# Layer normalisation after attention without a rotated channel basis: mean and mean square from one group of matmuls, spread by DMA

### What does this kernel compute?

```python
# x: (32 images, 32, 32, 128 channels); two residual layers, each behind a group norm _gn
x = x + _L0_conv_ref(_gn(x), accumulators)          # log of a product of exponentials, for each position
x = x + _L1_conv_ref(_gn(x), ...)                   # below

x = local_feat.reshape(B, T * N, C)                 # 32 x 1024 x 128
nf = x / max(sqrt(sum(x * x, -1)), 1e-12)
A = softmax(5.0 * (einsum('bnc,cd,bmd->bnm', nf, adj_w, nf)), -1)
h = einsum('bmc,dc->bmd', x, affine_w) + affine_b
h = einsum('bnm,bmc->bnc', A, h)
mu = mean(h, -1); var = mean(square(h - mu), -1)
h = (h - mu) / sqrt(var + 1e-5) * ln_g + ln_b       # the part that the change is about
h = where(h >= 0, h, 0.01 * h)
```

### What was edited?

`H` becomes the plain centring matrix (1 - 1/C on the diagonal, -1/C elsewhere), and `b1`, which is added to the values, gets a constant `KAPPA = LN_EPS**0.5`. One group of matmuls over the pair (output, its square) gives mean and mean square; VectorE forms the inverse root and mean times inverse root; both rows go to DRAM and come back as broadcasts, into `fac_of(n)` and `NU`. GpSimd multiplies and subtracts, ScalarE applies `ln_g` and `ln_b`, VectorE the leaky part. The `rows` matmul with `Bm` is gone. Six images instead of five are put away, and come back at b = 10 instead of 9; the token squares, norms and some roots move to other steps. The path for unbounded logits, which isn't taken here, changes too and is left out.

```diff
+KAPPA = LN_EPS**0.5
+PAIR_ROOM = (5, 1, 2)
-AWAY = 5
-BACK = 9
+AWAY = 6
+BACK = 10
...
             def load_rq(b, e):
                 n = 2 * b + e
-                sp.wait_ge(q_steps, 3 * (n + 1))
-                sp.dma_start(factor_rows[n, :].rearrange("(q n) -> q n", q=Q), qys[e][0:P:32, :]).then_inc(q_kept, 16)
+                sp.wait_ge(q_steps, 4 * (n + 1))
+                sp.dma_start(factor_rows[n, :, :].rearrange("t (q n) -> q t n", q=Q), qms[e][0:P:32, :, :])\
+                    .then_inc(q_kept, 16)
                 sp.wait_ge(q_kept, 16 * (n + 1))
-                sp.dma_start(fac_of(n), factor_rows[n:n + 1, :].broadcast_to([P, HW])).then_inc(rq_loaded[e], 16)
+                if n >= 2:
+                    sp.wait_ge(output_centred, n - 1)
+                else:
+                    sp.wait_ge(stat_steps, 5 * NS)
+                sp.dma_start(fac_of(n), factor_rows[n, 1:2, :].broadcast_to([P, HW])).then_inc(rq_loaded[e], 16)
+                sp.dma_start(NU[:, e, :], factor_rows[n, 0:1, :].broadcast_to([P, HW])).then_inc(rq_loaded[e], 16)
...
             def scale_output(b, e):
                 n = 2 * b + e
-                pool.wait_ge(rq_loaded[e], 16 * (b + 1))
-                pool.tensor_tensor(fac_of(n), out_of(n), fac_of(n), ALU.mult).then_inc(output_scaled, 1)
+                pool.wait_ge(rq_loaded[e], 32 * (b + 1))
+                pool.tensor_tensor(fac_of(n), out_of(n), fac_of(n), ALU.mult).then_inc(output_weighted, 1)
+                pool.wait_ge(output_weighted, n + 1)
+                pool.tensor_tensor(fac_of(n), fac_of(n), NU[:, e, :], ALU.subtract).then_inc(output_centred, 1)
...
-            def shift_rows(b, e):
+            def affine(b, e):
                 n = 2 * b + e
-                act.wait_ge(y_made, n + 1)
-                act.activation(out_of(n), (W1, W0)[e], ACT.Identity, bias=lb01[:, :], scale=SLOPE).then_inc(y_shifted, 1)
+                act.wait_ge(output_centred, n + 1)
+                act.activation(out_of(n), fac_of(n), ACT.Identity, bias=lbc[:, :], scale=gcol[:, :]).then_inc(affine_done, 1)
...
@@ ScalarE, opening and loop
                 tokens_upper(0)
+                token_squares(2)
                 norm_roots(1)
...
-                            if b + 2 < B:
-                                token_squares(b + 2)
-                        if k == 7 and b + 2 < B:
+                        if k == 8 and b + 2 < B:
                             norm_roots(b + 2)
-                        if k == 7 and 1 <= b <= B:
+                        if k == 8 and 1 <= b <= B:
                             deviation_roots(b - 1, 1)
...
+                        if k == 10 and b + 3 < B:
+                            token_squares(b + 3)
...
@@ VectorE
+                dve.wait_ge(q_steps, 4 * n + 3)
+                dve.tensor_tensor(qms[e][:, 0, :], w[:, 0:QH], y, ALU.mult).then_inc(q_steps, 1)
 
             def leaky(b, e):
                 n = 2 * b + e
-                dve.wait_ge(y_shifted, n + 1)
-                dve.scalar_tensor_tensor(out=out_of(n), in0=(W1, W0)[e], scalar=lbc[:, :], in1=out_of(n), op0=ALU.add,
+                dve.wait_ge(affine_done, n + 1)
+                dve.scalar_tensor_tensor(out=out_of(n), in0=out_of(n), scalar=SLOPE, in1=out_of(n), op0=ALU.mult,
                                          op1=ALU.max).then_inc(leaky_done, 1)
...
@@ VectorE's loop: clamp and tokens from k == 6 to 7, inverse_deviations(b - 1, 1) from 7 to 8, inverse_norms from 8 to 9
...
@@ TensorE
-            def deviations_into(w, squares):
+            def moments_into(w, pair):
                 for q in range(Q):
-                    last = pe.matmul(w[32 * q:32 * q + 32, 0:QH], Dm[:, :], squares[:, q * QH:(q + 1) * QH],
+                    last = pe.matmul(w[32 * q:32 * q + 32, 0:2 * QH], Dm[:, :], pair[:, :, q * QH:(q + 1) * QH],
                                      start=True, stop=True)
...
-            def rows(b, e):
-                n = 2 * b + e
-                pe.wait_ge(output_scaled, n + 1)
-                if e == 0:
-                    pe.wait_ge(q_steps, 3 * (n + 1) + 1)
-                elif b + 2 < B:
-                    pe.wait_ge(uTl_ready, 2 * (b + 2) + 2)
-                pe.matmul((W1, W0)[e], Bm[:, :], fac_of(n), start=True, stop=True).then_inc(y_made, 1)
...
-                        if k == 0 and b >= 2:
-                            rows(b - 2, 1)
...
-                            deviations(b - 1, 0)
-                        if k == 6 and b + 2 < B:
+                            moments(b - 1, 0)
+                        if k == 7 and b + 2 < B:
                             norms(b + 2)
                         if k == 7 and 1 <= b <= B:
-                            deviations(b - 1, 1)
+                            moments(b - 1, 1)
...
-                        if k == 13 and 1 <= b <= B:
-                            rows(b - 1, 0)
```

More of the change, by code:

```diff
@@ L46 @@
 LAG = 4
-PAIRS = 3
-AWAY = 5
-BACK = 9
+PAIR_ROOM = (5, 1, 2)
+PAIRS = len(PAIR_ROOM)
+AWAY = 6
+BACK = 10
 CAST = (3, 7, 11, 14)
@@ L72, in build @@
         b1 = sb("b1", [P, C])
-        Bm = sb("Bm", [P, C])
         Dm = sb("Dm", [P, 32])
@@ L78, in build @@
         lbc = sb("lbc", [P, 1])
-        lb01 = sb("lb01", [P, 1])
+        gcol = sb("gcol", [P, 1])
         gsum = sb("gsum", [P, B])
@@ L99, in build @@
         bB = sb("bB", [P, P], c=tmp)
-        gB = sb("gB", [P, C], c=tmp)
         squares = sb("squares", [P, C], c=tmp)
@@ L110, in build @@
         l1 = ExitStack()
-        OpF = sb("OpF", [P, 2, HW], c=l1)
+        general_room = ExitStack()
+        OpF = sb("OpF", [P, 2, HW], c=general_room)
+        general_room.close()
+        NU = sb("NU", [P, 2, HW], c=l1)
         ZB = sb("ZB", [P, NPOS], c=l1)
@@ L133, in build @@
         ZT = [ZB[:, :], room[0]]
-        pairs = [OpF[:, :, :]] + [r.rearrange("p (t c) -> p t c", t=2) for r in room[1:PAIRS]]
+        pairs = [room[i].rearrange("p (t c) -> p t c", t=2) for i in PAIR_ROOM]
         hf = room[3].rearrange("p (e c) -> p e c", e=2)
-        qys = [qy[:, :], room[4][:, 0:QH]]
+        qms = [room[4][:, 2 * QH * e:2 * QH * (e + 1)].rearrange("p (t c) -> p t c", t=2) for e in (0, 1)]
+        qa = room[4][:, 4 * QH:5 * QH]
         Op, F = OpF[:, 0, :], OpF[:, 1, :]
+        ga, gy = SQ[:, 0:HW], SQ[:, HW:2 * HW]
         GT = OpF[:, :, :].rearrange("p t c -> p (t c)")
@@ L201, in build @@
         rq_loaded = [sem(f"rq_loaded{e}") for e in (0, 1)]
-        output_scaled = sem("output_scaled")
-        y_made = sem("y_made")
-        y_shifted = sem("y_shifted")
+        output_weighted = sem("output_weighted")
+        output_centred = sem("output_centred")
+        affine_done = sem("affine_done")
         leaky_done = sem("leaky_done")
@@ L212, in build @@
         g_dma = sem("g_dma")
-        NCONST = 12
+        NCONST = 9
         block = ctx.enter_context(nc.Block())
@@ L240, in build @@
         GD_PREP, GA_PREP, GP_PREP = 18, 3, 5
-        GD_FIN, GA_FIN, GP_FIN = 9, 2, 2
+        GD_FIN, GA_FIN, GP_FIN = 10, 2, 2
         GD = GD_PREP + TT * GD_TILE + 2 * GD_FIN
@@ L244, in build @@
         GPE = GP_PREP + TT * GP_TILE + 2 * GP_FIN
-        GM = 16 * (Q + 2 * (Q + 1))
+        GM = 16 * (Q + 2)
         @block.sync
@@ L250, in _ @@
             sp.dma_start(aff_sb[:, :], aff_w).then_inc(params_loaded, 16)
-            sp.dma_start(gB[:, :], ln_g.rearrange("(o c) -> o c", o=1).broadcast_to([P, C])).then_inc(params_loaded, 16)
-            for t, v in ((bcol, aff_b), (lbc, ln_b)):
+            for t, v in ((bcol, aff_b), (lbc, ln_b), (gcol, ln_g)):
                 sp.dma_start(t[:, :], v.rearrange("(c o) -> c o", o=1)).then_inc(params_loaded, 16)
@@ L315, in general @@
                         at = GD_PREP + TT * GD_TILE + e * GD_FIN
[L316 to L320, removed]
+                        sp.wait_ge(g_dve, b * GD + (at + GD_FIN))
                         sp.dma_start(out[bass.ds(b, 1), :, half(e)].rearrange("o c n -> (o c) n"),
@@ L333, in _ @@
         def _(pool):
-            a = float(C) ** -0.5
-            kappa = a * a / (1 - a)
-            last = [[0, P]]
             n = 0
-            for t, v in ((ident, 0.0), (same_group, 1.0), (ones, 1.0), (H, -kappa), (mask, 1.0), (Dm, 1.0 / C)):
+            for t, v in ((ident, 0.0), (same_group, 1.0), (ones, 1.0), (H, -1.0 / C), (Dm, 1.0 / C)):
                 pool.memset(t[:, :], v).then_inc(consts_made, 1)
@@ L348, in _ @@
             select(ident[:, :], 1.0, 0, [[-1, P]]).then_inc(consts_made, 1)
-            select(H[:, :], 1.0 - kappa, 0, [[-1, P]]).then_inc(consts_made, 1)
+            select(H[:, :], 1.0 - 1.0 / C, 0, [[-1, P]]).then_inc(consts_made, 1)
             select(groups, 0.0, 0, [[-GC, G], [0, GC]], op=ALU.is_ge).then_inc(consts_made, 1)
-            select(mask[:, :], 0.0, 1 - P, [[0, 1]]).then_inc(consts_made, 1)
-            select(Dm[:, :], LN_EPS, 1 - P, [[0, 32]]).then_inc(consts_made, 1)
-            n += 5
+            n += 3
```

(111 more changed lines are left out.)

9 lines of the change are left out of this document (1 added, 8 removed).

### What does the profiler show before the change?

How to read it: one execution, slowest core, us unless ns; L and a number is a source line. 1 busy time by engine, 2 the same in 40 slices (tenths; PEclk the granted TensorE clock), 3 DMA queues, 4 the chain that set the end, 5 groups by cost and what they waited for, 6 DMA issues and landing times.

```text
span 1209.7 us, 21024 instructions
## 1 busy us (share of the span) xinstructions
PE 1106.2 (91%) x7516; PEld 813.5 (67%) x7516; DVE 874.0 (72%) x1512; ACT 933.0 (77%) x1805; POOL 480.6 (40%) x336
## 2 busy tenths in 40 slices
PE   0199999668999999999999999999999999999995
PEld 0065555347777777777777777777777777777773
DVE  7723545676777777778787777777777777777773
ACT  0499998337888888888888888888888888888873
POOL 0044554221444444444444444444444444444422
PEclk9999999768999999999999999999999999999997
DMA  8889999500111111131111111111111111111111
GB/s 352 348 347 392 414 413 396 221 35 18 53 54 53 53 53 59 56 140 53 60 56 61 60 56 53 53 56 59 53 53 53 62 54 53 53 53 54 53 44 63
DMA packets 37596, 141.32 MB, mean 117 GB/s; under 512 B 4721, under 2 KB 5489, under 8 KB 27249
## 3 DMA queue, kind: packets, MB, share of 16 engines
q1 hardware_dynamic: 37488, 139.94, 30.5%
HBM read 120.26 MB, written 19.66 MB: 116 GB/s over the span
## 4 chain that ended last, share of the span: by engine, by line
PE 73%; ACT 10%; DVE 6%; issue 6%; DMA 4%; POOL 0%; ACTq 0%; SPq 0%; POOLq 0%; DVEq 0%
PE PS L1046 18%; PE PS L1048 17%; PE PS L1047 17%; PE PS L1147 5%; PE PS L1021 4%; DVE st L644 4%; PE PS L1011 4%; DMA Wt<-acc 3%; PE PS L1064 2%; PE PS L1032 2%; PE PS L1052 2%; ACT hh L501 2%; ACT ZB L476 2%; ACT X L476 1%; PE PS L1058 1%
## 5 line engine op out<-in xcount | busy, mean ns | idle before, releaser
L806 DVE TENSOR_TENSOR Pl<-PS,Ph 128x512 fp32r<-128x512 f32 x512 | 350.7, 689 | 190.0 <-ACT PS L512 181.7
L512 ACT ACTIVATE PS<-PS 128x512 f32<-128x512 f32 x512 | 303.6, 593 | 30.6 <-PE PS L1048 26.8
L511 ACT ACTIVATE Ph<-PS 128x512 fp32r<-128x512 f32 x384 | 228.3, 595 | 108.3 <-PE PS L1048 108.1
L1046 PE MATMUL PS<-Ph,hh 128*128 128x512 f32 x512 | 236.3, 462 | 0.0
L1047 PE MATMUL PS<-Pl,hh 128*128 128x512 f32 x512 | 201.2, 393 | 0.0
L1046 PE MATMUL PS<-uTh,nTh 128*128 128x512 f32 x512 | 201.1, 393 | 0.0
L1048 PE MATMUL PS<-Ph,hl 128*128 128x512 f32 x512 | 200.9, 392 | 0.0
L1048 PE MATMUL PS<-uTh,nTl 128*128 128x512 f32 x512 | 200.9, 392 | 0.0
L1047 PE MATMUL PS<-uTl,nTh 128*128 128x512 f32 x512 | 200.4, 391 | 0.0
L363 POOL TENSOR_TENSOR LL<-LL 128x512 f32<-128x512 f32 x64 | 82.7, 1292 | 142.5 <-ACT LL L445 142.5
L1046 PEld LDWEIGHTS PS<-Ph,hh 128*128 128x128 f32 x512 | 96.3, 188 | 54.7 <-issue 33.5
(11 more groups left out here) (128 smaller groups left out, 1768.4 us busy)
## 6 DMA issues: line engine op xcount, KB each, us to landing
Wt<-acc SPq DMA_DIRECT2D x64, 1024.0 KB, 7.3
X<-x SPq DMA_DIRECT2D x16, 1024.0 KB, 20.3
SQ<-norm_rows SPq DMA_DIRECT2D x32, 512.0 KB, 3.7
out<-X SPq DMA_DIRECT2D x64, 256.0 KB, 2.0
X<-factor_rows SPq DMA_DIRECT2D x42, 256.0 KB, 3.1
OpF<-factor_rows SPq DMA_DIRECT2D x22, 256.0 KB, 3.1
out<-X SPq DMA_DIRECT2D x5, 512.0 KB, 4.5
X<-out SPq DMA_DIRECT2D x5, 512.0 KB, 5.4
```

The source lines that it names most:

```text
L511: act.activation(Ph[:, g % RING, :], sl, ACT.Exp, scale=SHARP)
L512: act.activation(sl, sl, ACT.Exp, scale=SHARP).then_inc(weights_ready, 1)
L806: dve.tensor_tensor(Pl[:, r, :], SL[r], Ph[:, r, :].bitcast(F32), ALU.subtract)\
L1046: pe.matmul(out_, lh, rh, start=start, stop=False)
```

### What were the times without the change?

| | before |
|---|---|
| median of three runs | 1208.85 us |
| the profiled execution's own time | 1211.39 us |
| its span | 1209.7 us |
| PE busy | 1106.2 us (91%) |
| ACT busy | 933.0 us (77%) |
| DVE busy | 874.0 us (72%) |
| POOL busy | 480.6 us (40%) |
| DMA, mean | 117 GB/s |

### What happened to the run time?

Run time went down by 3.3%.

| | before | after |
|---|---|---|
| median | 1207.55 us (4 runs) | 1167.55 us (4 runs) |
| range of the runs | 1205.69 to 1209.89 | 1164.44 to 1170.0 |
| the profiled execution's own time | 1211.39 | 1164.44 |
| its span | 1209.7 | 1162.4 |

The ratio is 0.9666, with a 95% interval of 0.9634 to 0.9699: 40.0 us less.

The account below looks back on a forecast made before the run. TensorE was taken to set the attention loop's pace at 29.1 us an image. Saving about 1.5 us an image, 46 us for 31 images, less 8 (VectorE) and 2 (ends), gives 36 us: 1172 us, between 1157 and 1200.

Parts of the forecast that it names:

- The removed matmuls: Attention loop, TensorE: two full-width row matmuls fewer per image, 0.85 us and, behind the values where a switch remains, 0.75; together 1.6.
- The wider moments: Attention loop, TensorE: moment matmuls go from 128 to 256 columns, adding 0.2 us for each half, 0.4 for an image.
- The removed wait: TensorE ahead of the token norms: earlier token squares take away a wait of about 0.2 us.
- norms and moments side by side: Attention loop, TensorE: placing these two matmul groups next to each other saves about 0.1 us.
- The loss to VectorE: VectorE's SBUF-only operations stretch while GpSimd works, VectorE rises towards 95%; 0.25 us of TensorE time lost per image, 8 in all.
- The ends: Before and after the loop: longer opening and longer last chain, with one more image away, cost about 2 us.
- The way to a slower end: Chain through two transfers and two GpSimd operations misses ScalarE's slot: 74 us lost, near 1237 us; slower by over 0.3%: 0.07.

### Why was the prediction right, and where its steps missed?

The forecast was 1172 us, within 1157 to 1200; measured were 1167.55 us against 1207.55, a ratio of 0.9666 (0.9634 to 0.9699). The mechanism was right. That the number came so close is partly luck, since misses of up to 0.4 us for an image cancelled, as is told below.

**The main cause** is TensorE's own time in a loop that TensorE paces. The change took away two fp32 matmuls of 128x128x512 for each image (the one that turned the channels back). With one such matmul put back at each of the two places, and nothing else altered, the kernel took 1222.28 us, 54.7 us more, or 1.77 us for an image. TensorE had been busy for 397.34 of 400 us before, with a granted clock of 1.00.

**The removed matmuls** were put at 0.85 us and, behind the values, 0.75 us. The second was mis-sized: the trace with the matmuls put back has 0.86 to 0.87 us at both places, as the trace of before has, and so 1.7 to 1.8 us for an image in place of 1.6. The argument that a switch would remain there and keep a part was not borne out.

**The wider moments** were put at 0.4 us for an image. The change gathers the mean beside the mean square, so that these matmuls have 256 columns instead of 128 and take 0.64 us instead of 0.43. With the mean's columns left out the kernel took 1155.99 us, 11.6 us less, near the 12 to 13 us of the columns. An image that nothing held up gave only 0.25 us of it, since the wait ahead of the token norms grew from 0.40 to 0.57 us; most of the rest is that four images which other waits had made about 1 us longer were no longer so.

**The removed wait** is the step that failed. The prediction let the 0.2 us ahead of the token norms vanish because the token squares are made earlier. They are, but the norms also write the PSUM bank from which VectorE reads the first half's moments. Before, VectorE's first step was the last to read it; now its fourth step, the mean row, is, and the norms wait for that one. In the chain that starts at 711.8 us of the trace of after, the two steps between take 0.61 and 1.26 us, while GpSimd works beside them; in the chain at 692.2 us the same two take 0.29 us each.

```profile
711.83 0.28 DVE L806 SCALAR_TENSOR_TENSOR X<-PS,X 128x128 f32<-128x128 f32 x1
712.14 0.61 DVE L809 TENSOR_TENSOR X<-X 128x128 f32<-128x128 f32 x1
712.79 1.26 DVE L811 SCALAR_TENSOR_TENSOR X<-X 128x128 f32<-128x128 f32 x1
714.09 0.29 DVE L814 TENSOR_TENSOR X<-PS,X 128x128 f32<-128x128 f32 x1
```

```profile
710.20 2.41 POOL L373 TENSOR_TENSOR nTl<-SQ,nTh 128x1024 fp32r<-128x1024 f32 x1 [1.10 <-ACT nTh L488]
712.55 1.35 POOL L379 TENSOR_TENSOR hl<-X,hh 128x512 fp32r<-128x512 f32 x1
```

So 0.40 us stand where 0.20 stood. These GpSimd operations (the lower parts of tokens and values) were there before the change: with the change's second GpSimd operation left out the wait stayed, 10.3 us in 29 images. With the squares put back at their old place the kernel took 1167.78 us, no difference; with the norms moved behind the second half's moments, 0.57 us later, it took 1152.62 us, and TensorE was busy for 400 of 400 us. Against that, norms and moments side by side save more than the 0.1 us that was given: start to start, and less 0.23 us for each ordinary matmul between, the two took TensorE 1.57 us before and 1.65 us after, although the wait is 0.2 us longer and the moments 0.21 us wider. That is a saving of about 0.3 us.

**The loss to VectorE** was estimated at 0.25 us for an image. The mechanism was right: the leaky operation rose from 747 to 1613 ns, and VectorE from 79% to 91% of the loop (95% was forecast). It cost TensorE 4.4 us in four long images of 29 (28.5 to 28.7 us where the others take 27.5), 0.15 us for an image of that trace. In three of them TensorE waited for VectorE's part of the queries, in the fourth for its mean row. One long image shows how. TensorE's wait (start us, length us), then VectorE, then GpSimd:

```profile
611.82 0.39 PE L1042 MATMUL PS<-uTh,nTl 128*128 128x512 f32 x1
613.11 0.50 PE L1040 MATMUL PS<-nTh,Whi 128*128 128x512 f32 x1 [0.91 <-DVE uTl L777]
```

```profile
608.79 1.37 DVE L809 TENSOR_TENSOR X<-X 128x128 f32<-128x128 f32 x1
610.19 1.34 DVE L811 SCALAR_TENSOR_TENSOR X<-X 128x128 f32<-128x128 f32 x1
611.57 0.29 DVE L814 TENSOR_TENSOR X<-PS,X 128x128 f32<-128x128 f32 x1
611.78 0.68 DVE L798 TENSOR_TENSOR Pl<-PS,Ph 128x512 fp32r<-128x512 f32 x1
612.38 0.68 DVE L777 TENSOR_TENSOR uTl<-PS,uTh 128x512 fp32r<-128x512 f32 x1
```

```profile
608.72 1.30 POOL L386 TENSOR_TENSOR X<-X 128x512 f32<-128x512 f32 x1 [5.99 <-DMA NU<-factor_rows]
610.09 1.29 POOL L388 TENSOR_TENSOR X<-X,NU 128x512 f32<-128x512 f32 x1
```

Each of VectorE's two small operations ends 0.14 to 0.15 us after the GpSimd operation beside it, and the third, with one operand in PSUM, takes 0.29 us. The queries come 0.91 us late. With the change's second GpSimd operation left out no image took over 27.8 us, and the kernel took 1158.91 us. But with both operations kept and the moments narrowed no image was long either, so the long ones depend on when the operations meet as well.

**The ends.** The longer opening and the longer last chain were put at 2 us lost. The last chain did grow: from the loop's last weighting matmul to the end it is 19.5 us before and 21.2 us after. The opening, from the second image's norms to the third image's values, got 3.0 us shorter instead. The trace of before shows where it lost time: TensorE waited 3.40 us for the squares ahead of the third image's norms, and its granted clock was 0.50, the level of 1.2 GHz, from 275 to 280 us.

```profile
275.43 1.08 PE L1052 MATMUL PS<-ZB,ones 128*32 128x256 f32 x8 [3.40 <-ACT ZB L476]
```

After the change that wait is gone, two others of 0.37 and 1.09 us stand there, and the clock is 1.00, the level of 2.4 GHz, from 265 us on. With the squares put back at their old place the wait was 2.17 us and the clock fell to 0.66 from 270 to 275 us, but only 0.7 us of the 3.0 were lost again. What gave the rest isn't settled.

**The way to a slower end** was that ScalarE, in order, would wait for GpSimd's two operations behind two transfers. From 600 to 1000 us its affine operation had 0.8 us of idle time before it in 28 executions together, so it kept its slot:

```profile
L540 ACT ACTIVATE X<-X,lbc,gcol 128x512 f32<-128x512 f32 x28 | 23.3, 832 | 0.8 <-POOL X L388 0.5
```

Together, start to start, for an image: 29.06 - 0.87 - 0.87 (the two row matmuls) + 0.22 (moments of the first half) + 0.08 (norms, moments of the second half and the wait ahead of them) = 27.6 us, where an undisturbed image takes 27.5 us; the 0.1 us left lies in distances that the trace doesn't tell apart. With the long images it is 27.69 us. So the net gain of an image is 1.37 us where 1.25 was forecast (1.5 less 0.25), and the misses behind it are larger than their sum: the row matmuls gave 0.14 us more, norms and moments side by side about 0.2 more, the long images cost 0.1 less, and the wait that was to vanish took 0.4 back.

### What carries over to other kernels?

Where an in-order engine is busy for 99% of a loop, price a change by the start-to-start distances on that engine, with and without the instruction, and check by putting an instruction of the same shape back. Then look at every wait whose count the diff alters: a wait for the fourth instead of the first step in another engine's chain of dependent operations stood at 11 us here, and swapping two neighbours that both had to run anyway returned 15 us. Moving work to idle engines is cheap only as far as their new operations leave the busy ones alone.

### What did the runs show of the hardware?

VectorE's operations with two SBUF operands were held up by GpSimd's, the same shape taking 0.29 or 1.3 us, and 680 to 2709 ns for 512 columns; with one operand in PSUM the leaky operation took 741 to 752 ns in all 54 executions from 300 to 1090 us. The Trainium skill (SBUF — State Buffer, "Who interferes with whom") has a VectorE instruction with two SBUF inputs contend with a GpSimd instruction that reads SBUF, and calls the contention on the port pair that the two share an exclusive lock. The trace agrees: the two small operations of the long image above end 0.14 to 0.15 us after the GpSimd operations beside them.

ScalarE's affine operation of 512 columns, from SBUF with scale and bias for each partition, took 832 ns in the mean; the one that it replaces, from PSUM with a constant scale, took 703 ns. Where the input lies and where the scale comes from both differ. Which of the two differences does it, no run here tells.
